# Second layer: where the last two instructions of a rotary tile stand on VectorE

### What is the reference?

```python
# layer 0: mixer = selective scan; feed-forward = 8 experts, the best two of each token
s = ssm(xn); g = silu(moe_top2(xn)); x = x + s * g
# layer 1: mixer = causal attention of one head; "feed-forward" = a block of its own:
#   16 heads of 64 (32 without and 32 with rotary positions), then 8 experts, two of them taken, and a shared one
q = concat([q_nope, rope(q_rope)]); k = concat([kv, rope(k_rope)])
att = softmax(mask(q @ k.T / 8)); y = (att @ v) @ Wo
def rope(x0, x1):                    # pairs of neighbouring columns
    return x0 * cos - x1 * sin, x0 * sin + x1 * cos
```

### Which lines change?

The two closing instructions of a rotary tile leave `rope` and become a function of their own, `end_rope`. For the first sequence it is called right behind `rope`, as before. For the other seven it is called in the following slot, behind that slot's `reduce_maxima` and ahead of the scan's work in it. No instruction is added or taken away, and the signals that others wait for (`rope_used` behind the fourth product, `rope_ready` behind the two closing instructions) stay with their instructions.

```diff
                     v.tensor_tensor(turned[:, 0, :], bk(6), sin_q[:], ALU.mult)
                     v.tensor_tensor(q_kind[:, 1, :], bk(5), sin_q[:], ALU.mult)
                     v.tensor_tensor(turned[:, 1, :], bk(6), cos_q[:], ALU.mult).then_inc(s["rope_used"], 1)
+
+                def end_rope(b, tile):
                     dve.wait_ge(s["rope_used"], 2 * b + tile + 1)
                     v.tensor_tensor(q_kind[:, 0, :], q_kind[:, 0, :], turned[:, 0, :], ALU.subtract).then_inc(s["rope_ready"], 1)
                     v.tensor_tensor(q_kind[:, 1, :], q_kind[:, 1, :], turned[:, 1, :], ALU.add).then_inc(s["rope_ready"], 1)
...
                     if 0 <= quad < QUADS:
                         reduce_maxima(quad, j)
+                    for tile, piece in ((0, "queries0"), (1, "queries1")):
+                        if (b := due(slot - 1, piece)) is not None and b >= 1:
+                            end_rope(b, tile)
                     if (at := chunk_due(slot, 0)) is not None and at != (SCANNED, 1):
                         scan.enter(dve, *at)
...
                     if (b := due(slot, "queries0")) is not None:
                         rope(b, 0)
+                        if b == 0:
+                            end_rope(b, 0)
                     if (b := due(slot, "queries1")) is not None:
                         rope(b, 1)
+                        if b == 0:
+                            end_rope(b, 1)
```

### What did one profiled run look like?

One profiled execution on the slowest core, in us unless ns is written; L12 is line 12 of the kernel. 1 busy time (PEld: TensorE's weight loads), 2 busy tenths in 40 slices (PEclk: granted clock), 3 DMA queues, 4 the chain that ended last, 5 costly groups with the idle time before them and its releaser, 6 DMA issues.

```text
span 1276.9 us, 19206 instructions
## 1 busy us (share of the span) xinstructions
PE 1093.6 (86%) x6753; PEld 691.8 (54%) x6753; DVE 961.0 (75%) x1490; ACT 623.0 (49%) x1111; POOL 306.7 (24%) x371
## 2 busy tenths in 40 slices
PE   7669999999676878889788988998998889899897
PEld 6557887888333434544544554464464346446454
DVE  6757887988367886888788798889889878654424
ACT  2647758565323534346545453654553552353531
POOL 2065554551312300410320231032033021000000
PEclk9769999999887789899988988997898999999998
DMA  7667777775325252345325433543433530130010
GB/s 188 188 198 252 227 228 221 233 225 167 117 53 138 77 125 68 94 116 118 101 69 115 126 103 90 113 126 85 99 105 112 110 84 27 37 65 28 16 45 17
DMA packets 97069, 150.24 MB, mean 118 GB/s; under 512 B 26984, under 2 KB 55984, under 8 KB 96912
## 3 DMA queue, kind: packets, MB, share of 16 engines
q1 hardware_dynamic: 73840, 72.33, 22.6%
q0 software_dynamic: 22976, 76.43, 19.6%
q10 hardware_dynamic: 160, 0.26, 0.1%
HBM read 124.33 MB, written 11.54 MB: 106 GB/s over the span
## 4 chain that ended last, share of the span: by engine, by line
PE 37%; DVE 20%; issue 7%; ACT 5%; DMA 2%; POOL 2%; SPq 0%; another core or an unknown queue 0%; DVEq 0%; ACTq 0%; POOLq 0%
PE bank L1245 8%; DVE neg_max L1767 4%; PE bank L1274 3%; PE bank L1325 3%; DVE sc_state L298 2%; PE bank L1339 2%; PE bank L1334 2%; PE bank L1293 2%; ACT probs L1569 2%; PE bank L1251 2%; PE bank L1329 2%; DMA q_all<-turned_rows 2%; PE bank L1253 2%; DVE sc_y L315 1%; PE bank L1316 1%
## 5 line engine op out<-in xcount | busy, mean ns | idle before, releaser
L1569 ACT ACTIVATE probs<-bank 128x1024 f32<-128x1024 f32 (+1 forms) x192 | 169.3, 882 | 285.6 <-PE bank L1251 204.0
L1767 DVE TENSOR_REDUCE neg_max<-bank 128x2 f32<-128x1024 f32 (+3 forms) x256 | 203.4, 815 | 131.4 <-PE bank L1251 81.3
L1245 PE MATMUL bank<-q_all,kk 49*128 49x512 f32 (+3 forms) x1024 | 203.2, 496 | 48.6 <-ACT probs L1569 30.1
L212 POOL DMA_DIRECT2D sc_bc_wide<-scan_bc x128 | 73.0, 572 | 442.8 <-DVE sc_ub L291 238.8
L1245 PEld LDWEIGHTS bank<-q_all,kk 49*128 49x128 f32 x1024 | 86.6, 194 | 150.3 <-ACT probs L1569 56.7
L1293 PE MATMUL bank<-kr,q_all 48*128 48x512 f32 (+3 forms) x512 | 115.5, 487 | 45.5 <-DVE neg_max L1767 45.2
L779 PE MATMUL bank<-xcol,wst 128*128 128x256 f32 x624 | 149.9, 384 | 0.6 <-ACT xcol L841 0.6
L298 DVE TENSOR_TENSOR_SCAN sc_state<-sc_a,sc_ub 128x1024 f32<-128x1024 f32 x64 | 145.9, 2280 | 0.0
L900 POOL DMA_INDIRECT xrow<-sorted_in,token_of x78 | 103.3, 1325 | 121.2 <-PE bank L766 64.1
L779 PEld LDWEIGHTS bank<-xcol,wst 128*128 128x128 f32 x624 | 114.2, 193 | 13.6 <-issue 0.9
L1274 PE MATMUL bank<-probs,vaug 128*32 128x512 f32 (+3 forms) x1024 | 98.9, 484 | 0.0
(11 more groups left out here) (307 smaller groups left out, 1803.5 us busy)
## 6 DMA issues: line engine op xcount, KB each, us to landing
sc_bc_wide<-scan_bc POOLq DMA_DIRECT2D x128, 512.0 KB
wst<-in_wexp SPq DMA_DIRECT2D x39, 512.0 KB
q_all<-q_kind SPq DMA_DIRECT2D x94, 128.0 KB, 4.3
rec_wide<-head_recips SPq DMA_DIRECT2D x31, 256.0 KB
p_t<-gates_turned SPq DMA_DIRECT2D x14, 512.0 KB
sorted_out<-xrow SPq DMA_DIRECT2D x7, 640.0 KB
rows_all<-in_x SPq DMA_DIRECT2D x8, 256.0 KB, 5.6
sorted_in<-rows_all SPq DMA_DIRECT2D x8, 256.0 KB, 5.6
```

Source lines behind the costliest of these rows:

```text
L1245: mm(bank[1][:, par, at:at + n], kk[rows, b % 2, kt * P:(kt + 1) * P], q_all[rows, quad // 2 % 3, pair, kt * P:L].bitcast(F32), start=(at ...
L1569: af(probs[:, slot % RING, :, 0:width], bank[1][:, :, 0:width], ACT.Exp, scale=0.125).then_inc(s["p_ready"], 1)
L1767: last = v.tensor_reduce(neg_max[:, quad % 2, pr:4:2, i], bank[0][:, :, at:at + (i + 1) * P], AX, ALU.max, negate=True)
```

### How fast was the old version?

| | |
|---|---|
| median of 3 runs | 1270.45 us (1266.95 to 1274.91) |
| the profiled execution's own time | 1278.83 us |
| its span in the trace | 1276.9 us |
| TensorE matmul busy | 1093.6 us (86%) |
| VectorE busy | 961.0 us (75%) |
| ScalarE busy | 623.0 us (49%) |
| GpSimd busy | 306.7 us (24%) |
| mean granted TensorE clock | 0.918 of full speed |
| chain that ended last | TensorE 37%, VectorE 20%, issue 7%, ScalarE 5%, DMA 2% |

### What did the forecast say?

TensorE and VectorE in turn were taken to set the second layer's slots. 14 places x 1.21 us gave at most 17 us; three quarters, 13 us, were counted, so 1257.5 us was predicted, range 1249 to 1269 us.

### What happened to the run time?

Change in run time: -0.6%.

The change made the kernel a little faster: 1264.38 us median of 7 runs (1261.49 to 1266.92) against 1270.45 us (1265.4 to 1279.03). The ratio is 0.994 with a 95% interval of 0.9915 to 0.9966, so 0.6%, or 7.6 us of 1270.45; 13 us had been forecast.

What follows compares the result with a forecast made beforehand.

Steps and rivals of the forecast that it cites:

- The direction: Whole kernel: predicted faster; chances 0.50 for faster by over 1%, 0.46 within 1%, 0.04 slower by over 1%.
- the range: Whole kernel: time predicted between 1249 and 1269 us, around 1257.5 us.
- the mechanism at one tile: Second layer: VectorE's next reduction comes 1.21 us earlier, and TensorE, idle 2.01 or 2.04 us for it, gains all 1.21.
- the count of places: Second layer: seven sequences with two tiles make 14 places, at most 14 x 1.21 = 17 us.
- The reserve of a quarter: Off the 17 us, leaving 13: not all TensorE waits are long, last sequence lacks a scan, gains partly become other waits.
- The strongest way to the other side: SyncE's queue: second tile's delayed spreading holds up denominators and row maxima; 1 us at each of 7 sequences, 1277 us.
- The transfers' delay: Spreading transfers of the queries: start about 1.2 us later, several slots before they are needed.
- the 1.21 us: VectorE's two closing instructions, 0.61 and 0.60 us; made up from idle time, 1.19 us behind first tile, 0.72 behind second.

### Why the prediction held in direction and was too high in size

The direction, the range and the mechanism at one tile were right; the gain was forecast at 13 us and came to 7.6 us (ratio 0.994, 0.9915 to 0.9966). The mis-sized term is the count of places: 14 were counted, at three quarters of their worth, and only the 7 second ones gave. The reserve of a quarter had been taken for other reasons, so that the time still fell into the range is in part luck.

**What was right.** The prediction said that the next row maxima stand straight behind a tile's two closing instructions on VectorE and that TensorE waits for them. It waited 2.01 us behind the first tile; with the change it waits 0.68 us, 1.33 us less (forecast 1.21). The strongest way to the other side, that the second tile's later transfers would hold up what is queued behind them, did not come: the second tile moved alone made the kernel faster by 0.9%. The transfers' delay was not 1.2 us at both tiles as said: counted from the start of the turn in sequence 3, the first of them was issued 0.10 us later at the first tile (4.23 instead of 4.13) and 1.00 us later at the second (4.24 instead of 3.24).

**What was wrong.** "Seven sequences with two tiles make 14 places", of whose 17 us three quarters should come. Only the second tile of a sequence gave. With the first tile's instructions moved alone the kernel took 1274.13 us against 1272.41 us (ratio 1.0032, 1.0 to 1.0064); with the second tile's alone 1263.65 us (0.9914, 0.9886 to 0.9942). TensorE's two waits of a sequence, behind the first and behind the second tile (sequence 3), are

```
before                   2.01 + 2.04 = 4.05 us
first tile moved alone   0.68 + 3.38 = 4.06 us
second tile moved alone  2.01 + 0.70 = 2.71 us
both moved (the change)  0.68 + 2.04 = 2.72 us
```

**The main cause.** The second tile's turn does not follow TensorE. In sequences 1, 2, 3, 5 and 6, before and after, it begins 0.08 us after the first tile's latents (the third part of a query tile, which is not turned) have landed in `q_all`. Those are copied by ScalarE behind a router exponential, which waits for VectorE's router logits two slots on. VectorE runs from the first turn to those logits without a stop, 10.00 us before and 9.87 us after, with the closing instructions in that sum wherever they stand. So the second turn came no earlier (14.96 instead of 15.03 us behind the first in sequence 3), while TensorE arrived 1.40 us earlier and waited that much longer for what follows it: 3.38 us instead of 2.04 us with the first tile moved alone. With both moved, the second tile's own gain brings this back to 2.04 us. When the latents' transfers were given a semaphore of their own, the turns were 12.87 us apart in sequences 2, 5 and 6, the wait behind the second tile was gone there, and the kernel took 1250.61 us (0.9826, 0.9782 to 0.9869).

**How it was misread.** The prediction saw that VectorE must make up the 1.21 us out of idle time, and counted 1.19 us ahead of a reduction soon behind the first tile. The 1.19 us were used up as forecast, but VectorE's idle time between the two turns stayed (1.19 + 1.42 us before, 2.75 us after): all of it now stands ahead of the second turn. The 1.42 us there before were put down by the profile to TensorE's products, which a gain on TensorE would have moved; in fact a landing ended it, and that hung on VectorE itself.

**VectorE's load by itself was not the limit.** With the closing instructions left out in seven sequences, 17 us of work less, the kernel took 1265.33 us (0.9922, 0.9888 to 0.9955), not better than with the work moved by more than the runs can tell; VectorE was idle for 3.43 us ahead of the second turn of sequence 3, which again began 0.08 us behind the landing.

**Where it shows.** The time from the start of ScalarE's exponential in the slot of the first tile to that nine slots on, added up over the seven sequences, one trace each:

| kernel | sum of 7 stretches, us | less than before | measured ratio |
|---|---|---|---|
| before | 282.7 | | 1 |
| the change | 275.6 | 7.1 | 0.994 |
| first tile alone | 285.7 | -3.0 | 1.0032 |
| second tile alone | 272.6 | 10.1 | 0.9914 |
| latents on their own semaphore, no change | 271.9 | 10.8 | 0.988 |
| the same with the change | 261.5 | 21.2 | 0.9826 |

The 7.1 us of the change come near its measured 7.6 us. Sequence by sequence they scatter, from 2.5 us more (sequence 1) to 3.0 us less (sequence 5), so only the sums are read here. The 11.9 us between the two profiled spans are more, but 3.2 us of them lie ahead of the second layer's first exponential.

**What stays open.** Whether the second tile alone is better than both: 0.9914 and 0.994 have intervals that overlap, and the medians are 1263.65 and 1264.38 us. Whether the first tile alone makes the kernel slower: its interval begins at 1.0. And whether the change is worth more once the latents are split off: in the traces 10.4 us (271.9 - 261.5) against 7.1 us, in the times 7.8 us against 7.6 us.

### What carries over to other kernels?

Before a gain on one engine is multiplied by the number of places, follow it to the next place: if the engine that made the reduction early begins its next long piece on something that hangs on its own sum of work, a reordering within that sum moves the other engine's wait and does not remove it. The idle time "to be used up" has to be asked what ends it, and a wait with several conditions is settled by comparing the start with the landing of each transfer it counts, not by the name beside it. A counter that is shared by transfers of different use can make a wait longer than its data needs: here the split of one semaphore was worth 1.2% (0.988, 0.9838 to 0.9922), about twice the change itself.

### What did the runs show of the hardware that was not expected?

The price of a wait on TensorE can be more than its length. In sequence 3 the granted clock of the 10 us behind the wait was 1.00 after 0.70 us of waiting and 0.69 after 3.38 us, between the levels of 2.4 and 1.2 GHz; six matmuls there took 2.84 us and 4.18 us. Behind 2 us of waiting the clock was lower too. The rows are the 5 us behind the first tile's wait, before (2.01 us of waiting) and with the change (0.68 us); the figure behind the busy times is the granted clock:

```profile
672.90:677.90 5.00, 4.99 (x26) 3.81 (x26) 4.93 (x8) 0.60 (x1) 0.56 (x1) 0.66 0.89 138
```

```profile
669.96:674.96 5.00, 5.00 (x36) 3.48 (x36) 5.00 (x6) 0.60 (x1) 0.56 (x1) 1.00 0.66 123
```

TensorE's work from that wait to where it was ready for the second tile's products took 7.24 us before (672.91 to 680.15 us) and 5.66 us with the change (669.96 to 675.62). So the change won 1.58 us there beyond the shorter wait, and lost it again at once: the new wait for the values copy is 1.55 us. Over the 30 us from the first turn on, in the order before, first tile alone, second alone, both:

```profile
667.90:697.90 30.00, 25.87 (x141) 12.84 (x141) 25.68 (x41) 15.16 (x23) 1.63 (x3) 0.89 0.55 116
```

```profile
665.90:695.90 30.00, 24.30 (x137) 11.69 (x138) 24.10 (x40) 13.66 (x22) 1.63 (x3) 0.89 0.55 116
```

```profile
671.60:701.60 30.00, 27.20 (x168) 13.70 (x169) 27.06 (x43) 17.92 (x26) 1.63 (x3) 0.94 0.54 116
```

```profile
666.30:696.30 30.00, 25.64 (x147) 12.18 (x147) 26.59 (x42) 16.24 (x25) 1.63 (x3) 0.94 0.55 116
```

One wait of 3.38 us cost as much clock as two of 2 us (0.89), and the two kernels with a single wait of 2 us stand at 0.94. No run separates the clock's part in the kernel's time from the rest.

In sequence 3 the two latents transfers took 3.4 to 3.6 us from issue to landing when the first was issued 4.4 to 4.6 us behind the last rotary one of the same tile (with the change and before), 4.1 and 4.3 us when it was 3.3 us behind it (closing instructions left out), and 6.9 and 7.2 us when it was 0.8 us behind it (the change, with ScalarE's copies put ahead of the router's exponential; a load of the scan, issued together with that rotary one, was under way too). The Trainium skill, "DMA: Bandwidth & Descriptors", section "Anatomy of one DMA — SWDGE (gpsimd) path", gives a fixed cost of about 2.0 us and a part that grows with the bytes, for one transfer on another path; an estimate by it for the 128 KB of one of these is 2.3 us. The rows here lie above that, and show that issuing a small transfer earlier behind others need not make it land earlier by as much.
